# Three 16-head attentions in slots: repeating the softmax reciprocals over a head's columns on GpSimd instead of VectorE

### Which function is being tuned?

```python
# for each batch and head; d = 8, 16 heads side by side in 128 columns
scores = einsum('bhqd,bhkd->bhqk', q, k) * scale      # + mask
attn = softmax(scores, axis=-1)
out = einsum('bhqk,bhkd->bhqd', attn, v)              # back to (b, s, 128)
x = x + out @ W_o                                     # L2x: no W_o
```

### What does the change do?

The 32 copies of `rrep` in each of the three stages leave VectorE's list. GpSimd makes `rrep` instead, as the broadcast reciprocals plus a broadcast zero, behind the `kmask` product of the batch two later (and in L0x behind that batch's mask terms), after a wait for VectorE's reciprocal. VectorE no longer waits for its own reciprocal. `zero` is one more 128x1 memset in each stage's preparation. What TensorE does with `rrep` is as before.

```diff
-        spare = t("spare", [128, 1])
+        spare, zero = t("spare", [128, 1]), t("zero", [128, 1])
...
             then(nc.gpsimd.memset(spare[:], 0.0))
+            then(nc.gpsimd.memset(zero[:], 0.0))
...
-        prepared = 11 + 2 * causal
+        prepared = 12 + 2 * causal
...
+                def repeated(g, a, b):
+                    pool.wait_ge(*r_steps.at(g, b + 1))
+                    nc.gpsimd.tensor_tensor(rrep[:, batch(b)].rearrange("p (h d) -> p h d", h=H),
+                                            rrec[:, b, :].unsqueeze(2).to_broadcast([128, H, HD]),
+                                            zero[:].unsqueeze(2).to_broadcast([128, H, HD]), ALU.add).then_inc(r_ready.sem, 1)
...
                         if where_mask and not (first and b < 2):
                             masked_terms(*before(g, a, b, 2, G), first)
+                        if not (first and b < 2):
+                            repeated(*before(g, a, b, 2, G))
                         if b == 2 and not last:
                             masks(g + 1, 1 - a)
...
                     v.reciprocal(rrec[:, b, :], rsum[:, b, :]).then_inc(r_steps.sem, 1)
-                    dve.wait_ge(*r_steps.at(g, b + 1))
-                    v.tensor_copy(rrep[:, batch(b)].rearrange("p (h d) -> p h d", h=H),
-                                  rrec[:, b, :].unsqueeze(2).to_broadcast([128, H, HD])).then_inc(r_ready.sem, 1)
```

### Where does the old version spend its time?

How to read it: one execution, slowest core, us unless ns; L and a number is a source line. 1 busy time by engine, 2 the same in 40 slices (tenths; PEclk the granted TensorE clock), 3 DMA queues, 4 the chain that set the end, 5 groups by cost and what they waited for, 6 DMA issues and landing times. The chain is left out here.

```text
span 2817.5 us, 58974 instructions
## 1 busy us (share of the span) xinstructions
PE 2232.0 (79%) x16936; PEld 1422.0 (50%) x16940; DVE 2047.1 (73%) x6284; ACT 1560.2 (55%) x6701; POOL 804.2 (29%) x1100
## 2 busy tenths in 40 slices
PE   5999899989999964277508887998868887999845
PEld 2555455557765653277504444555435554566634
DVE  6888799988876768323436667887978887566677
ACT  4777566653333331033207996777457776556557
POOL 2111322300000003764576652211445543000022
PEclk9999899999998965599958999999989999999967
DMA  6400100000000012398710000000000000000000
GB/s 196 177 1 1 35 24 23 11 1 1 0 1 1 0 60 82 98 289 270 228 51 2 1 1 24 16 23 1 1 1 2 2 1 8 16 16 15 8 8 23
DMA packets 94208, 121.08 MB, mean 43 GB/s; under 512 B 15696, under 2 KB 52112, under 8 KB 93712
## 3 DMA queue, kind: packets, MB, share of 16 engines
q1 hardware_dynamic: 76560, 84.87, 9.4%
q0 software_dynamic: 8192, 16.79, 2.1%
q10 hardware_dynamic: 9216, 16.78, 1.6%
HBM read 74.35 MB, written 44.04 MB: 42 GB/s over the span
## 5 line engine op out<-in xcount | busy, mean ns | idle before, releaser
L746 ACT ACTIVATE L3a_probs<-L3a_scored,L3a_nmax 128x128 f32<-128x128 f32 x512 | 198.9, 390 | 80.8 <-POOL L3a_nmax L571 79.2
L1228 ACT ACTIVATE L0x_probs<-bank,L0x_nmax 128x128 f32<-128x128 f32 x512 | 179.8, 377 | 85.8 <-DVE L0x_nmax L1256 85.0
L1228 ACT ACTIVATE L0a_probs<-bank,L0a_nmax 128x128 f32<-128x128 f32 x512 | 179.8, 378 | 58.7 <-DVE L0a_nmax L1262 54.4
L1228 ACT ACTIVATE L2x_probs<-bank,L2x_nmax 128x128 f32<-128x128 f32 x512 | 179.8, 379 | 56.0 <-DVE L2x_nmax L1262 53.7
L2611 ACT ACTIVATE L2a_probs<-bank,L2a_nmax 128x128 f32<-128x128 f32 x512 | 179.7, 425 | 24.6 <-DVE L2a_nmax L2654 20.4
L617 PE MATMUL bank<-L3a_kmask,L3a_qT 128*128 128x512 f32 x256 | 137.9, 621 | 22.3 <-POOL L3a_kmask L589 22.1
L2073 DVE COPY L1f_y<-bank 128x512 f32<-128x512 f32 x64 | 43.8, 690 | 152.9 <-PE bank L1939 152.9
L2528 POOL TENSOR_TENSOR L2a_vmask<-L2a_v,L2a_temperature 128x512 f32<-128x512 f32 x128 | 130.9, 1044 | 70.9 <-PE bank L2545 64.0
L1861 POOL DMA_INDIRECT L1f_got<-slot_y,L1f_rows x128 | 121.9, 952 | 97.0 <-DMA slot_y<-L1f_y 58.5
L2917 ACT ACTIVATE L3x_probs<-bank,L3x_nmax 128x128 f32<-128x128 f32 x256 | 91.2, 383 | 104.9 <-DVE L3x_nmax L2960 104.9
L1851 POOL DMA_INDIRECT slot_x<-L1f_xn_all,L1f_rows x128 | 123.5, 964 | 79.1 <-DVE L1f_rows L2066 40.4
(11 more groups left out here) (680 smaller groups left out, 6464.0 us busy)
## 6 DMA issues: line engine op xcount, KB each, us to landing
slot_x<-zeros SPq DMA_DIRECT2D x64, 256.0 KB, 3.4
L1f_x_in<-slot_x SPq DMA_DIRECT2D x64, 256.0 KB
L1f_w_in<-L_ffn_keys SPq DMA_DIRECT2D x256, 64.0 KB
slot_y<-L1f_y ACTq DMA_DIRECT2D x64, 256.0 KB
L1f_values_w<-L_ffn_values SPq DMA_DIRECT2D x8, 512.0 KB, 6.3
x_res<-x SPq DMA_DIRECT2D x4, 512.0 KB, 6.5
w_L_ffn_W<-L_ffn_W SPq DMA_DIRECT2D x2, 1024.0 KB, 8.9
L0x_ctxT<-ctx_T SPq DMA_DIRECT2D x8, 256.0 KB, 3.1
```

Of the source, the lines that this page charges most:

```text
L746: done = nc.scalar.activation(probs[:, u % 4, batch(c)], src[:, batch(c)], ACT.Exp, bias=nmax[:, b, h:h + 1], accum_out=rsum[:, b, h:h + 1])
L1228: done = nc.scalar.activation(probs[:, u % 4, batch(c)], S_BANK[j][:, batch(c)], ACT.Exp, bias=nmax[:, b, h:h + 1], accum_out=rsum[:, b, h ...
```

### What were the times without the change?

| what | value |
|---|---|
| median of 3 runs | 2822.7 us (2821.81 to 2828.4) |
| profiled execution: own time, span | 2819.19 us, 2817.5 us |
| whole span: PE, DVE, ACT, POOL busy | 79%, 73%, 55%, 29% |
| first and last row maximum of L0a | 39.7 and 279.3 us |
| first and last row maximum of L2x | 1712.2 and 1953.5 us |
| `rrep` copy in L0x, first and last start | 316.2 and 589.6 us |
| `rrep` copy in L0a, ns min/median/max of 32 | 226/228/1049 |
| `rrep` copy in L0x, ns min/median/max of 32 | 226/227/1107 |
| `rrep` copy in L2x, ns min/median/max of 32 | 226/228/1047 |
| L2x, 1741 to 1927 us: PE, DVE, ACT, POOL busy | 174.85, 163.31, 144.18, 37.40 us of 186 |

### What happened to the run time?

The edit saved 0.57% of the run time.

The changed kernel takes 2809.09 us (median of 7 runs, 2798.76 to 2815.13) against 2822.7 us (7 runs, 2821.02 to 2828.4). The ratio of the runs is 0.9943, with a 95% interval of 0.9928 to 0.9957: faster by about 16 us, 12 to 20 (the two medians lie 13.6 us apart).

A forecast was written before the change was run, and what follows sets the result against it. The prediction took L0a and L2x as nearly bound by TensorE and L0x as bound by VectorE. Gains of about 4, 4 and 9 us summed to 17 us, for a forecast of 2806 us, range 2794 to 2818.

The forecast's parts named there:

- TensorE bounds L0a and L2x, and only the copy inside the busy run of VectorE counts: L0a and L2x: TensorE nearly binds; only the copy where VectorE never rests pays, 0.45 us a group, about 4 us in L0a.
- The same 4 us for L2x: L2x: the copy in VectorE's busy stretch, 0.45 us a group, was to give about 4 us, as in L0a.
- start up to 0.8 us later, with several us in hand: GpSimd's key products behind its new operation: start up to 0.8 us later, with several us in hand.
- its way to the other side: L0x: GpSimd's pieces and shifted key products stretch VectorE's small steps, or masks come late; about 2835 us; slower 0.06.
- About half of 16 us, 9 us, in L0x: L0x, bound by VectorE: about half of the copies' 16 us won, 9 us, since TensorE is close behind.
- GpSimd's piece at 0.4 us, with room: GpSimd: about 0.4 us for each new piece, with room, being 25 to 66 us busy in those stretches.
- TensorE's transposes of the repeated reciprocals: TensorE: these transposes come after a batch's value products and should not wait.
- The 17 us predicted: Whole kernel: the sum of about 4 us in L0a, 4 us in L2x and 9 us in L0x.

### Why was the prediction right, and where its terms were off?

**The main cause.** The kernel became faster, by about 16 us of 2823, mainly because VectorE's list no longer holds 32 copies in each of three attentions, and because GpSimd's pieces in their place are off the path. With the repetition left out on both engines the ratio was 0.9937, against 0.9943 with it on GpSimd. With VectorE's copies kept but freed from their overlap with GpSimd the ratio was 0.9998. In the traces the changed stages give 7.8 and 9.0 us over seven group spacings each (two pairs of traces); for all eight groups that is some 9 to 10 of the 16 us, an estimate (times 8/7). Another 3.1 us come from L3a, the attention of layer 3, which the change doesn't touch. The rest, 3 to 4 us, isn't located; the interval of 12 to 20 us leaves room for it to be nothing. One more run of the changed kernel took 2809.13 us where 17 of the kernel before had a median of 2820.82.

**TensorE bounds L0a and L2x, and only the copy inside the busy run of VectorE counts: right for L0a, nearly to the number.** The prediction took 0.45 us a group, about 4 us for the stage. The group spacing fell from 31.0 to 30.5 us, 3.2 to 3.3 us over the seven spacings. TensorE's wait for the exponentials, 0.74 us, fell to 0.20. Of VectorE's 11.7 us in six groups nearly all came back as waiting for scores: 23.5 to 35.0 us. The most stretched copies, 1.04 us each, gave nothing: with all stretching removed and the copies kept, VectorE saved 7.2 us in L0a and the stage gained 1.3 us, which the shorter copy in the busy run accounts for (0.45 to 0.23 us, six times).

**The same 4 us for L2x: wrong in size, 0.8 us.** The step that failed was that key products behind the new operation "start up to 0.8 us later, with several us in hand". They moved into VectorE's normalisation, which the prediction had not looked at in this stage. GpSimd now runs, in a row, the repetition, the mask terms of the next group and the key product, and the product falls on the four normalisation pieces. GpSimd's and VectorE's timelines after:

```profile
1779.65 0.40 POOL L1059 TENSOR_TENSOR L2x_rrep<-L2x_rrec,L2x_zero 128x128 f32<-128x128 f32 x1 [6.80 <-DVE L2x_rrec L1286]
...
1782.05 1.04 POOL L1072 TENSOR_TENSOR L2x_kmask<-L2x_kT,L2x_scaled_mask 128x512 f32<-128x512 f32 x1
...
1782.41 1.52 DVE L380 TENSOR_SCALAR L2x_xn<-x_res,ln_scale,ln_shift 128x128 f32 x4
```

The same four pieces before:

```profile
1786.47 1.10 DVE L380 TENSOR_SCALAR L2x_xn<-x_res,ln_scale,ln_shift 128x128 f32 x4
```

When GpSimd did this key product ahead of the repetition, seven spacings of L2x fell from 209.9 to 207.5 us, which is 3.1 us below before and close to the predicted size. TensorE's waits for the exponentials show the same (us in total, times, longest): as long after the change as before it, and shorter only with the key product ahead:

```profile
PE bank L1107 <- ACT L2x_probs L1228: 15.4, 27, 0.7
...
PE bank L1118 <- ACT L2x_probs L1239: 15.4, 27, 0.7
...
PE bank L1120 <- ACT L2x_probs L1241: 11.1, 24, 0.7
```

The prediction had named such collisions only for L0x, as its way to the other side. They are real there too: 28 pieces of normalisation went from 9.1 to 13.8 us, and TensorE, which had not waited for normalised rows before, waits for them six times. But they weigh less than what the removal gives, and with the key product ahead, which takes these waits away, seven spacings of L0x were 237.9 us, no clear gain over 238.6 and 237.3:

```profile
PE bank L387 <- DVE L0x_xn L380: 3.1, 6, 0.5
```

The Trainium skill (SBUF — State Buffer, SBUF: two separate sides) says that GpSimd and, in some of its operations, VectorE take one shared port pair as an exclusive lock, held for a whole instruction, so that the later one blocks. The trace agrees in kind: in L0a before, the key product started at 132.97 us and took 1.04 us, and the copy that started at 133.05 took 1.04 us in place of 0.23:

```profile
132.97 1.04 POOL L1063 TENSOR_TENSOR L0a_kmask<-L0a_kT,L0a_scaled_mask 128x512 f32<-128x512 f32 x1 [6.00 <-PE bank L1099]
...
133.05 1.04 DVE L1277 COPY L0a_rrep<-L0a_rrec 128x128 f32<-128x128 f32 x1
```

**About half of 16 us, 9 us, in L0x: direction right, size too high.** Two traces give 3.8 and 5.1 us in seven groups. Even with no repetition on any engine L0x gained only 5.8 us, and TensorE was then busy 219 of its 237 us. That TensorE is what kept the gain from being larger fits, but isn't shown. With L0x alone changed the whole kernel gained about 7.6 us, which looks like the predicted 9, but 3.1 of them were in the untouched stage.

**GpSimd's piece at 0.4 us, with room: right.** It took 0.40 us, and TensorE's transposes of the repeated reciprocals wait for nothing new (1.6 us in 8 times in each stage, before and after).

**What the sum did not have.** The 17 us predicted and the 16 measured agree better than their terms, and this is luck. The terms say 4, 4 and 9; the traces say about 4, 1 and 4 to 6 (seven spacings times 8/7), and 3.1 us in L3a, which no step foresaw. L3a's code is the same, but VectorE's list ahead of it is shorter. Two of its group spacings, each over a change to a new pass of the loop, went from 39.0 and 39.1 to 37.2 and 37.3 us. In the trace before, VectorE takes up the new pass late; TensorE's two matmuls of its scores had started at 2191.53 us and taken 1.12. The last line is the same instruction after the change, where these matmuls had started at 2188.16: VectorE begins 1.85 us behind their start before and 0.71 us after:

```profile
2190.05 0.68 DVE L800 COPY L3a_probsT<-bank 128x512 f32<-128x512 f32 x1
2193.38 0.06 DVE L776 MEMSET L3a_start<- 128x1 f32 x1 [2.65 <-PE bank L617]
...
2188.87 0.06 DVE L776 MEMSET L3a_start<- 128x1 f32 x1 [1.51 <-ACT L3a_probs L746]
```

With 48 idle memsets added to VectorE's list of the kernel before, and nothing moved, L3a took 312.3 us. In all three traces of kernels whose VectorE list is as long as before, L3a took 315.6 to 315.8 us; in all eight traces of other lengths, 312.3 to 312.8. That the length of the list ahead of it is the cause follows from these runs; which instruction must lie where does not. The same padding made seven spacings of L0x 6.5 us longer. In the kernel before, the changed stages show no such loss: their full group spacings differ by at most 0.2 us within a stage, whether or not a new pass of the loop begins in them. So a loss of this kind, taken away, isn't what these stages gained.

### What carries over to other kernels?

Price an operation taken off an engine by where it stands: the copies ahead of a wait for TensorE gave nothing, the one in the run of VectorE that never rests gave its full 0.45 us a group. When an engine's list gets a new wait, follow what stands behind it to where it lands, and ask whom it hits there. When a change is worth less than half a per cent, compare the spacing of groups in the stages that it touches and in those that it doesn't; an instruction list of another length went with 3 us less in one unchanged stage and over 6 us more in another.

### What was unexpected of the hardware?

- The length of one engine's instruction list goes with another time of unchanged loops: L3a 315.8 to 312.3 us and L0x 242.4 to 248.9 us (seven spacings) with 48 memsets at the start of the program, the latter with gaps of 2.37 and 2.18 us at the first instruction of a pass.
- Single runs of one kernel scatter: seven of the changed kernel over 16 us (2798.76 to 2815.13), seven of the kernel before over 7, but 25 later ones of the kernel before over 18 (2814.32 to 2832.38), so a wider spread isn't shown to be the change's. One source is visible in L0x: from its first normalisation to its first multiplication by the divisors it took 55.1 us at a mean granted clock of 0.79 in one trace of the changed kernel and 49.2 us at 0.96 in the other. Later in L0x, in a trace of the changed kernel, TensorE idled 0.59 and 0.74 us, and the key projection behind took 1.89 us in place of 1.12, as at the lower of its two clock levels (1.2 against 2.4 GHz) for much of it; before the change the same two idle times (0.58 and 0.74 us) were followed by 1.12 us. Behind the first two, such slow key projections (1.5 us and more) are two of six in both traces before, and five and three in those after. What decides between the two, and what it cost L0x, these traces don't show.
- A VectorE operation stretched by GpSimd can last about as long as GpSimd's operation: a copy of 0.23 us took up to 1.05 us in L0a beside a key product of 1.04.
